# An attention and mixture-of-experts block: the tail in steps, 112 and 64 inner rows, five down products, results scaled by ScalarE

## The diff under test

- The inner rows of a tile, 88 and 88 before, are split 112 and 64. The 64 rows stand twice on the partitions, so that one product contracts their high and low half together: five down products instead of six. The two groups of rows share one PSUM bank, and VectorE takes the low halves in two operations.
- Of the eight weight pieces, those that the shared expert uses come first (0, 1, 2 in place of all four up pieces, with 4 and 5 for the down weights); pieces 6, 3 and 7 are loaded and split during the shared tiles, in four parts each.
- The layer norm of the last batch, its routing and the table are spread over steps -3 to 23 (before: ahead of the loop, and steps 0 to 9).
- Ten shared additions and the low half of piece 6 stand ahead of the last scatter on GpSimd, the low half of piece 7 behind it.
- The results of the routed tiles are scaled and written by ScalarE (before: VectorE).

```diff
+    HA, HB = 112, 64
-              for k in range(KK) for h in range(2)]
+              for h in (1, 0) for k in range(KK)]
-        STAGE_OF = [0, 1, 0, 1, 2, 0, 1, 2]
+        STAGE_OF = [0, 1, 0, 1, 2, 1, 2, 2]
+        PARTS = 4
...
@@ loads (SyncE)
-            for n in (2, 3, 5, 6):
-                sp.wait_ge(piece_lo_set, {2: 1, 3: 2, 5: 3, 6: 4}[n])
...
+            sp.wait_ge(piece_lo_set, 1)
+            stage_piece(2)
+            sp.wait_ge(piece_lo_set, 2)
+            stage_piece(5)
...
             for n in range(UNR, NSH):
                 sp.wait_ge(tile_transposed, n - UNR + 1)
+                if n == 12:
...
+                    stage_piece(3)
+                if n == 24:
+                    sp.wait_ge(down_lo_set, 3)
+                    stage_piece(7)
...
@@ GpSimd
             down_lo(4)
+            down_lo(5)
             inverse_std(2 * B - 1)
-            for n in range(5, len(P2)):
-                down_lo(n)
-            for n in range(5):
+            for n in range(10):
                 shared_add(n)
+            down_lo(6)
             begin_scatter(B - 1)
             for j in range(2 * TT):
                 scatter(j)
                 if j % 2:
-                    shared_add(5 + j // 2)
+                    shared_add(10 + j // 2)
...
             end_scatter(B - 1)
-            for n in range(5 + TT + NE // 2, NSH):
+            down_lo(7)
+            for n in range(10 + TT + NE // 2, NSH):
                 shared_add(n)
...
@@ ScalarE
-            for n in (2, 4, 3, 5):
+            for n in (4, 2, 5):
                 weights_hi(n)
...
-                if g == -3:
-                    weights_hi(6)
-                if g == 0:
-                    for m in range(2):
-                        rows_hi(2 * B - 1, m)
-                    weights_hi(7)
-                if g == 3:
+                if g in (1, 4):
+                    rows_hi(2 * B - 1, g // 4)
+                if g == 8:
                     router_exps(B - 1)
+                if 9 <= g < 9 + PARTS:
+                    weights_hi_part(6, g - 9)
+                if 14 <= g < 14 + PARTS:
+                    weights_hi_part(3, g - 14)
+                if 20 <= g < 20 + PARTS:
+                    weights_hi_part(7, g - 20)
...
+                    if what == "dn" and home:
+                        act.wait_ge(down_product, n + 1)
...
+                        nc.scalar.activation(ys[:, m, :], ps[:, 6 + m % 2, 0:D], ACT.Copy,
+                                             scale=gain[:, m:m + 1]).then_inc(result_evacuated, 1)
...
@@ VectorE
-            for n in range(4):
-                weights_lo(n)
+            weights_lo(0)
+            weights_lo(1)
+            own_lo(4)
+            weights_lo(2)
+            own_lo(5)
...
             statistics(2 * B - 1, (B - 1) * TT)
-            modulate_last(B - 1)
-            own_lo(5)
...
+                if -3 <= g < -3 + TT:
+                    modulate_last(B - 1, g + 3)
+                if g in (2, 5):
+                    rows_lo(2 * B - 1, g // 3)
-                if g == 2:
+                if g == 7:
                     router_logits(B - 1)
-                if g == 4:
+                if g == 9:
                     router_choice(B - 1)
...
-                if g == 6:
+                if g == 15:
                     expert_rows(B - 1)
                     router_rows(B - 1)
+                if g == 16:
                     router_idxs(B - 1)
-                if g == 7:
+                if g == 17:
                     dve.wait_ge(running_counts, B + 1)
-                    table_columns()
-                if g == 9:
+                    table_counts()
...
+                if g == 23:
                     table_rows()
+                if 24 <= g < 24 + PARTS:
+                    weights_lo_part(3, g - 24)
...
-                        nc.vector.tensor_tensor(aT_lo[:, m % 2, :, :], pst2(m), aT_hi[:, m % 2, :, :],
+                        nc.vector.tensor_tensor(aT_lo[:, m % 2, :], pst2(m)[0:HA, 0, :], aT_hi[0:HA, m % 2, 0, :], ALU.subtract)
+                        nc.vector.tensor_tensor(aT_hi[0:HB, m % 2, 1, :], pst2(m)[HB:128, 1, :], aT_hi[HB:128, m % 2, 1, :],
                                                 ALU.subtract).then_inc(act_t_lo, 1)
...
-                        nc.vector.tensor_scalar(ys[:, m, :], ps[:, 6 + m % 2, 0:D], gain[:, m:m + 1], 1.0 / WSCALE,
-                                                ALU.mult, ALU.mult).then_inc(result_evacuated, 1)
...
@@ TensorE
                     if what == "up":
                         pe.wait_ge(tile_t_lo, n + 1)
                         if n == 0:
-                            pe.wait_ge(piece_lo_set, 4)
+                            pe.wait_ge(piece_lo_set, 2)
+                        if n == NSH:
+                            pe.wait_ge(piece_lo_set, 3 + PARTS)
...
                         pe.wait_ge(act_ready, n + 1)
-                        for k in range(2):
-                            last = nc.tensor.transpose(ps[0:HI, 4 + m % 2, k * 128:(k + 1) * 128],
-                                                       hh[:, m % 2, k * HI:(k + 1) * HI], ident[:, :])
+                        if n > 0:
+                            pe.wait_ge(act_t_lo, n)
+                        nc.tensor.transpose(ps[:, 4, 0:128], hh[:, m % 2, 0:128], ident[:, :])
+                        last = nc.tensor.transpose(ps[:, 4, 128:256], hh[:, m % 2, INTER - 128:INTER], ident[:, :])
...
-                        for k in range(2):
-                            last = split_product(ps[:, 6 + m % 2, 0:D], aT_hi[:, m % 2, k, :], aT_lo[:, m % 2, k, :],
-                                                 w2_hi[:, k, w], w2_lo[:, k, w], k == 0, k == 1)
+                        split_product(ps[:, 6 + m % 2, 0:D], aT_hi[0:HA, m % 2, 0, :], aT_lo[:, m % 2, :],
+                                      w2_hi[0:HA, 0, w], w2_lo[0:HA, 0, w], True, False)
+                        nc.tensor.matmul(ps[:, 6 + m % 2, 0:D], aT_hi[:, m % 2, 1, :], w2_hi[:, 1, w],
+                                         start=False, stop=False, skip_group_check=True)
+                        last = nc.tensor.matmul(ps[:, 6 + m % 2, 0:D], aT_hi[:, m % 2, 1, :], w2_lo[:, 1, w],
+                                                start=False, stop=True, skip_group_check=True)
```

More of the change, by code:

```diff
@@ L264, in adaln_moe_kernel @@
         result_evacuated = sem("result_evacuated")
-        gates_loaded = sem("gates_loaded")
+        gates_loaded = [sem(f"gates_loaded{k}") for k in range(2)]
         shared_added = sem("shared_added")
@@ L361, in run_tiles, with route_bank @@
                 tile_step(g // UNR, g % UNR)
+        def route_bank(b):
+            return (LG_BANK, R_BANK) if b < B - 1 else (5, 5)
         def pst1(m):
@@ L438, in stage_piece @@
                 if n < 2 * KK:
-                    src = w13_t[n // 2, :, (n % 2) * w:(n % 2 + 1) * w]
+                    h = 1 - n // KK
+                    src = w13_t[n % KK, :, h * w:(h + 1) * w]
                 else:
                     h = 1 if n < 2 * KK + 2 else 0
-                    src = w2_t[n % 2, :, h * w:(h + 1) * w]
-                sp.dma_start(STAGE[STAGE_OF[n]][0:p, 0:w], src).then_inc(piece_loaded[STAGE_OF[n]], 16)
+                    rows = w2_rows[0:HA] if n % 2 == 0 else w2_rows[HA:INTER]
+                    src = rows[:, h * w:(h + 1) * w]
+                p = src.shape[0]
+                for at in range(0, P2[n][2], p):
+                    sp.dma_start(STAGE[STAGE_OF[n]][at:at + p, 0:w], src).then_inc(piece_loaded[STAGE_OF[n]], 16)
             def load_shared(n):
@@ L452, in _ @@
             stage_piece(4)
-            for n in (2, 3, 5, 6):
-                sp.wait_ge(piece_lo_set, {2: 1, 3: 2, 5: 3, 6: 4}[n])
[L455 to L461, removed]
+            sp.wait_ge(piece_lo_set, 1)
+            stage_piece(2)
+            sp.wait_ge(piece_lo_set, 2)
+            stage_piece(5)
+            sp.wait_ge(head_projected, B * NH)
+            sp.wait_ge(shared_rows_stored, 16 * B)
+            for r in range(UNR):
+                load_shared(r)
+                if r in (2, UNR - 1):
+                    of = slice(0, 2) if r == 2 else slice(2, B)
+                    sp.dma_start(gates[:, of, :], mscr[of, 5 * D:6 * D].unsqueeze(0).to_broadcast(
+                        [128, 2 if r == 2 else B - 2, D])).then_inc(gates_loaded[r // 4], 16)
             sp.wait_ge(down_lo_set, 1)
             sp.wait_ge(own_lo_set, 1)
-            stage_piece(7)
+            stage_piece(6)
             sp.wait_ge(ln2_done, B * TT)
@@ L806, in _, with weights_hi_part @@
                 attention(b)
-            for n in (2, 4, 3, 5):
+            for n in (4, 2, 5):
                 weights_hi(n)
-            def ahead(g):
-                if g == -3:
-                    weights_hi(6)
-                if g == 0:
-                    for m in range(2):
-                        rows_hi(2 * B - 1, m)
-                    weights_hi(7)
```

(101 more changed lines are left out.)

83 lines of the change are left out of this document (42 added, 41 removed).

## The computation

```python
h = layernorm(x) * (1 + ca) + sa
x = x + ga * attention(h)               # 16 query heads, 4 key/value heads, causal
h = layernorm(x) * (1 + cb) + sb
probs = softmax(h @ gate_w.T)
weights, indices = top_k(probs, 2)
y = sum over experts i of (silu(h @ w1[i].T) * (h @ w3[i].T)) @ w2[i].T * combine[:, i]
z = (silu(h @ sw1.T) * (h @ sw3.T)) @ sw2.T
out = x + gb * (y + z)
```

## Baseline

| | |
|---|---|
| time, median of 3 runs | 1449.62 us |
| time of the profiled execution | 1449.13 us |
| its span | 1447.5 us |
| TensorE (PE) busy | 1293.9 us, 89% |
| VectorE (DVE) busy | 1268.1 us, 88% |
| ScalarE (ACT) busy | 807.2 us, 56% |
| GpSimd (POOL) busy | 902.2 us, 62% |
| chain that ended last, largest line | POOL results L677, 5% |

### Its profile

The page is one execution under the profiler, slowest core; times in us unless marked ns, Lnnn a source line. Parts: engine busy times, 40 slices in busy tenths (PEclk is TensorE's granted clock), DMA queues, the critical chain, the costliest instruction groups (busy, mean ns, idle before and its releaser), DMA issues. The chain is left out here.

```text
span 1447.5 us, 29331 instructions
## 1 busy us (share of the span) xinstructions
PE 1293.9 (89%) x9791; PEld 908.8 (63%) x9791; DVE 1268.1 (88%) x2874; ACT 807.2 (56%) x2213; POOL 902.2 (62%) x1108
## 2 busy tenths in 40 slices
PE   2869999999999999999999999999998469999950
PEld 0337766766676677667666766776666348888840
DVE  5989889999989989999999999898986567999967
ACT  3248637843882596378438825963794544444420
POOL 0465458657856774786578557747864555556555
PEclk7899999999999999999999999999999789999985
DMA  6350131123104210411231043004132624344437
GB/s 244 102 145 17 30 81 38 34 71 94 47 1 107 70 35 20 116 42 34 60 103 45 5 101 76 27 16 118 45 122 73 189 63 123 104 126 129 127 120 255
DMA packets 78654, 121.30 MB, mean 84 GB/s; under 512 B 11711, under 2 KB 49730, under 8 KB 77388
## 3 DMA queue, kind: packets, MB, share of 16 engines
q1 hardware_dynamic: 66604, 96.18, 24.4%
q0 software_dynamic: 7680, 19.06, 3.9%
q10 hardware_dynamic: 4224, 4.19, 0.8%
HBM read 49.96 MB, written 29.57 MB: 55 GB/s over the span
## 5 line engine op out<-in xcount | busy, mean ns | idle before, releaser
L563 POOL TENSOR_TENSOR pr<-pr,rinv 128x512 f32<-128x512 f32 (+3 forms) x512 | 361.8, 737 | 155.0 <-DVE rinv L982 154.4
L553 POOL TENSOR_TENSOR rot<-rot,rt 128x512 f32<-128x512 f32 x160 | 208.8, 1310 | 206.3 <-DMA rt<-rot 205.2
L725 ACT ACTIVATE pr<-ps,negm 128x512 f32<-128x512 f32 (+3 forms) x512 | 266.0, 536 | 96.5 <-DVE negm L977 96.0
L977 DVE TENSOR_REDUCE negm<-ps 128x1 f32<-128x512 f32 (+3 forms) x512 | 221.8, 479 | 22.9 <-PE ps L1420 22.0
L711 ACT CAST qk_hi<-rot 128x512 f16<-128x512 f32 x160 | 99.2, 620 | 237.8 <-POOL rot L553 237.6
L988 DVE SCALAR_TENSOR_TENSOR pt_lo<-ps,pt_hi 128x512 f16<-128x512 f32 (+1 forms) x384 | 215.6, 590 | 4.1 <-ACT pt_hi L733 4.1
L959 DVE TENSOR_TENSOR rot<-ps,ropes 128x1024 f32<-128x1024 f32 x160 | 194.6, 1221 | 23.7 <-PE ps L1337 16.7
L733 ACT ACTIVATE pt_hi<-ps 128x512 f16<-128x512 f32 (+1 forms) x384 | 188.0, 533 | 19.0 <-PE ps L1439 14.8
L1439 PE MATMUL ps<-ident,pr 128*128 128x128 f32 x1280 | 171.2, 277 | 16.9 <-DVE pt_lo L988 14.9
L1439 PEld LDWEIGHTS ps<-ident,pr 128*128 128x128 f32 x1280 | 139.9, 142 | 33.1 <-DVE pt_lo L988 16.5
L1335 PE MATMUL ps<-qk_hi 128*128 128x512 f16 (+3 forms) x512 | 153.7, 300 | 7.2 <-ACT pr L725 7.2
(11 more groups left out here) (206 smaller groups left out, 3060.5 us busy)
## 6 DMA issues: line engine op xcount, KB each, us to landing
rt<-rot SPq DMA_DIRECT2D x320, 128.0 KB, 2.4
xt<-expert_in SPq DMA_DIRECT2D x80, 130.0 KB, 2.1
yk<-results SPq DMA_DIRECT2D x16, 512.0 KB, 6.6
stage<-w_t SPq DMA_DIRECT2D x4, 1408.0 KB
expert_in<-hm_b SPq DMA_DIRECT2D x8, 512.0 KB, 6.1
xt<-expert_in SPq DMA_DIRECT2D x32, 128.0 KB, 2.3
out<-yo ACTq DMA_DIRECT2D x8, 512.0 KB, 5.0
rows_b<-mod_rows SPq DMA_DIRECT2D x8, 384.0 KB, 3.8
```

Source lines behind the costliest of these rows:

```text
L553: nc.gpsimd.tensor_tensor(rt1[:, r, :], rt1[:, r, :], rt2[:, r, :], ALU.subtract).then_inc(qk_rotated, 1)
L563: last = nc.gpsimd.tensor_tensor(p, p, rinv[:, slot, i:i + 1].to_broadcast([128, w]), ALU.mult)
L725: nc.scalar.activation(pr[:, slot, P_AT[i]:P_AT[i] + w], ps[:, bank, col:col + w], ACT.Exp, bias=negm[:, slot, i:i + 1], accum_out=rsum[:, ...
L977: nc.vector.tensor_reduce(negm[:, slot, i:i + 1], ps[:, bank, col:col + 128 * (i + 1)], AX.X, ALU.max, negate=True).then_inc(max_ready, 1)
```

## A guess before measuring

TensorE was taken to bound the routed stage, and GpSimd's work behind the last row scatter to set the shared stage's end; savings of 8 and 9 us off 1449.6 gave 1432.5 us, range 1422 to 1442.

## On the chip

The edit saved 0.58% of the run time.

The changed kernel takes 1440.71 us (median of 5 runs, 1440.24 to 1442.1) against 1449.62 us (median of 5 runs, 1447.4 to 1450.85). The ratio is 0.9942 with a 95% interval from 0.9928 to 0.9957: 8.9 us faster, where 17.1 us had been forecast.

What follows compares the result with a forecast made beforehand.

Steps and rivals of the forecast that it cites:

- The term ahead of the routed stage, 9 us: Shared stage: first routed result goes out at about 1233 us instead of 1242, a saving of 9 us.
- The beginning of the sum: Shared stage: tile 0 begins at about 1141 us; routing ends at step 16, putting the last row scatter at about 1187.
- 34.7 us that GpSimd needs for scatters, padding rows and additions: Shared stage, from the last row scatter on: GpSimd needs the same 34.7 us as in the kernel before.
- then the last low half and the outstanding additions, about 12 us more: End of the shared stage: last low half and outstanding additions take about 12 us until the first routed result at about 1233.
- The term of the routed stage, 8 us: Routed stage, bound by TensorE: one of six down products fewer in each of 80 tiles saves about 8 us.
- a tile should take about 1.89 us: Routed stage: a tile of 1.99 us loses one down product of 0.11 us.
- Moving the scaling to ScalarE changes no bound: Routed stage: scaling moves from VectorE without changing a bound, since ScalarE is busy 19.16 of 40 us.
- The way to the other side: Routed stage: ScalarE's in-order handshakes set 2.15 us a tile, losing 13 us; no shared gain, 1462 us; chance of slower 0.05.

## Review

### Why the prediction was half right

The forecast was 1432.5 us, from 8 us in the routed stage and 9 us ahead of it. The time came out at 1440.7 us. The direction and the places were right, and each of the two terms was too large: 8.9 us were gained where 17.1 had been forecast. The main cause: the change without its split of the inner rows (six products of 88 rows, the scaling on ScalarE) takes 14.8 us off, to 1434.9 us, and the split into 112 and 64 takes about 6 us of it back. It puts a VectorE operation beside GpSimd's longest one, TensorE waits 6.99 us behind the two, and this costs more than the split gains in the routed stage.

**What the change gained came from the tail in steps.** With the new order of weights, layer norm, routing and additions alone, six down products and the scaling left on VectorE, the kernel took 1436.4 us against 1447.7 us for the kernel before on the same chip, 11.3 us less. In the kernel before, ScalarE cast the first shared tile only at 1149.8 us, behind weight pieces whose loads it had waited for, and the first up product ran at 1150.7; after, VectorE's low half of that tile follows the first row tile of the last layer norm at 1142.6, and the product runs at 1143.1. TensorE's wait ahead of it fell from 16.6 us to 7.6 us with the new order alone, and to 8.9 us in the changed kernel. The split and the move of the scaling, on top of it, brought the time to 1440.7 us rather than further down.

**The term ahead of the routed stage, 9 us, was mis-sized: it measured 4.2 us** (5.0 us counted from the same point in the attention). The beginning of the sum held. Tile 0 was forecast to begin at about 1141 us and its first product ran at 1143.1; the last row scatter was forecast at about 1187 and began at 1189.0. The next part was taken over from the kernel before as 34.7 us that GpSimd needs for scatters, padding rows and additions. It measured 27.7, and 6.0 of the 7.0 us between the two are waits for issue ahead of padding rows that are gone after the change; that was luck, since the prediction did not see them.

The step that failed is the last one, "then the last low half and the outstanding additions, about 12 us more". It took 21.4 us, because it counted GpSimd alone. GpSimd's additions wait for the results of the shared tiles, and these were held up. One VectorE operation that takes the low half of a weight piece, 0.88 us long by itself, fell beside GpSimd's own low half of 4.05 us and took 7.59 us, and TensorE waited 6.99 us behind it. With the four VectorE operations of that kind put six steps earlier, and nothing else changed, each took 0.89 us, this last part took 16.4 us instead of 21.4, and the kernel took 1433.6 us, ratio 0.9886 (0.987 to 0.9903) to the kernel before. The first routed result came 6.0 us earlier, counted from the same point in the attention: 4.0 us of that behind the begin of the last row scatter, where the collision is, and 2.0 us ahead of it, where the code is the same and TensorE was granted a mean clock of 1.00 (2.4 GHz throughout) instead of 0.94. So the collision is the main cause of what this term lacked, and the 12 us were about 4 us short even without it.

What made the two meet was the split itself, a cost that the prediction had put at nothing. Taking the low half of 112 and of 64 rows is two VectorE operations of 0.29 us each where one of 0.42 us stood before. The prediction looked at the step of a routed tile, where VectorE has room once the scaling is gone, and not at the shared tiles, where VectorE is the fullest engine: it is busy 19.14 of the 20 us from 1180 to 1200, TensorE 15.74. All three kernels with the split that left the weight operations in place show one operation of 7.59 us; of the two with six products, neither does. With six products and the scaling on ScalarE, the four weight operations were over 0.7 us before GpSimd's low half began, each took 0.88 us, and the kernel took 1434.9 us, 0.9897 (0.9881 to 0.9914) to the kernel before. So in this arrangement the split made the kernel slower, by about 6 us.

On the collision the Trainium skill, page "SBUF — State Buffer", section "SBUF: two separate sides", says that VectorE and GpSimd share a pair of SBUF ports as an exclusive lock, for which a VectorE operation with two SBUF inputs contends with a GpSimd operation that reads SBUF, and that the loser blocks for a whole instruction. The traces agree in the main, though they show the waiting and not the ports: the blocked operation has two SBUF inputs, while operations that read PSUM ran at 0.29 to 0.42 us beside the same GpSimd low half in the kernel with the weight operations six steps earlier. By the same section of the Trainium skill the one that starts first has the ports, and here the measurement differs: the VectorE operation begins at 1215.43, 0.60 us ahead of a GpSimd addition, and still outlasts that addition, the low half and part of the additions behind it, with GpSimd's padding-row issue running when it began. In the kernel with six products and the scaling on ScalarE one began 0.48 us ahead of an addition and was done in its 0.88 us, and the addition took 0.99 us instead of 0.74. What decides between the two is not shown.

**The term of the routed stage, 8 us, was mis-sized: it measured 2.6 us.** The step that failed is "a tile should take about 1.89 us", taken as 1.99 us less one product of 0.11 us. Tiles of 1.88 us do occur, but the mean is 1.935, because TensorE's weight loads now stand for about 0.17 us in one tile of three, with no engine named that they wait for (23 gaps, 4.0 us in a stretch of 130 us). With the load of the expert's number and the addresses made from it left out, so that all routed tiles use one expert's weights, nearly all steps were 1.86 to 1.89 us and the 80 tiles 5.0 us shorter. With the 2.6 us these make 7.6 us, close to the 8 that were forecast. Register work in TensorE's own instruction stream had fitted behind six products, where the trace has no wait for issue, and does not fit behind five. The row by which TensorE is busy for all of 40 us, before as after, could not show how little room lay beneath it.

**"Moving the scaling to ScalarE changes no bound" was wrong for this change.** With the scaling put back on VectorE and the five products kept, a routed tile took 2.015 us instead of 1.935, the kernel 1446.3 us, VectorE was busy 38.27 of 40 us, and the gaps for issue on TensorE grew from 4.0 to 11.9 us in 130 us. With six products it makes no difference (1.972 and 1.973 us a tile). The move pays for the second low-half operation of the split.

**The way to the other side did not happen.** ScalarE's order was to set the step at 2.15 us, a number with no row behind it; the routed tiles stayed at 1.935, ScalarE was busy 27.41 of 40 us, and all of the excess over 1.88 went when the register work did.

Left open: what five products are worth when nothing collides. With the weight operations six steps earlier the kernel had a ratio of 0.9886 (0.987 to 0.9903) with five and 0.9909 (0.9884 to 0.9935) with six, and with six one weight operation still took 1.92 us beside GpSimd's additions. Open too is which part of the new order gave how much of the 11.3 us.

### What to carry to other kernels

A saving on the engine that bounds one stage is paid for on other engines in every stage that shares the code; ask what a tile costs each engine in the stage that is bound otherwise, here 0.29 us of VectorE in 32 shared tiles. Here the price came less from those 0.29 us than from the shift that they caused, which moved one operation into a collision. When weight preparation is spread over steps, place VectorE operations with two SBUF inputs where GpSimd has no long operation, and expect any change of a tile's cost to move them. When the bounding engine is relieved by a few per cent, look at the room of what lies next under it, its own instruction stream included.

### What the runs showed of the hardware

- A VectorE operation of 0.88 us with two SBUF inputs took 7.59 us beside a chain of GpSimd operations: longer than the longest of them, 4.05 us, so it was held through several in a row. Three kernels show the same 7.59 us.
- Halving the columns of a VectorE operation that reads PSUM saved little: 128 columns took 0.29 us, 256 columns 0.42 us, so two operations for 112 and for 64 rows cost more than the one for 88 rows, 0.29 us a tile.
- Register loads and computed addresses in TensorE's stream cost 5.0 us over 80 tiles once the products of a tile took 1.88 us; behind products of 1.99 us a tile they had left no gap.
- The same code took different times with the granted clock: from the same point in the attention to the last row scatter 75.2 and 75.5 us in two executions with a clock of 1.00 between 1150 and 1180 us, and 77.2 us in two with 0.94.
